# Expert routing in a macaron block: one ranking pass, an unrolled FFN and a transposed compaction

**Profile.** One profiled execution on the slowest core, in us unless ns is written; L12 is line 12 of the kernel. 1 busy time (PEld: TensorE's weight loads), 2 busy tenths in 40 slices (PEclk: granted clock), 3 DMA queues, 4 the chain that ended last, 5 costly groups with the idle time before them and its releaser, 6 DMA issues. The chain is left out here.

```text
span 1437.3 us, 21824 instructions
## 1 busy us (share of the span) xinstructions
PE 1149.3 (80%) x7692; PEld 688.4 (48%) x7692; DVE 769.0 (54%) x1448; ACT 861.2 (60%) x1142; POOL 360.5 (25%) x409
## 2 busy tenths in 40 slices
PE   3323999996559829999999999999958333999996
PEld 2222898895325413333333333333326222898895
DVE  6577777772578812343331313332228577777772
ACT  3301644542249729999999999999933301544542
POOL 0004366453100001212121212212100004466453
PEclk9655999998779958999999999999979655999998
DMA  7801444432626789070734437170034701444432
GB/s 234 276 0 30 110 107 120 109 85 26 194 73 222 183 191 184 8 97 14 95 44 62 64 41 90 19 98 11 9 108 139 263 1 29 110 107 120 108 85 27
DMA packets 87669, 139.99 MB, mean 97 GB/s; under 512 B 9088, under 2 KB 63232, under 8 KB 84224
## 3 DMA queue, kind: packets, MB, share of 16 engines
q1 hardware_dynamic: 75296, 122.09, 35.3%
q0 software_dynamic: 12288, 16.79, 6.6%
HBM read 92.38 MB, written 46.40 MB: 97 GB/s over the span
## 5 line engine op out<-in xcount | busy, mean ns | idle before, releaser
L1284 ACT ACTIVATE probs<-psum 128x1024 f32<-128x1024 f32 (+3 forms) x640 | 509.5, 994 | 19.2 <-PE psum L1386 16.8
L1401 PE MATMUL psum<-probs,v_ones 128*32 128x512 f32 (+3 forms) x2560 | 303.6, 547 | 0.6 <-ACT probs L1284 0.6
L1386 PE MATMUL psum<-q_rows,k_rows 49*128 49x512 f32 (+3 forms) x1280 | 252.3, 450 | 16.7 <-ACT probs L1284 10.6
L1386 PEld LDWEIGHTS psum<-q_rows,k_rows 49*128 49x128 f32 x1280 | 115.6, 186 | 288.6 <-ACT probs L1284 267.3
L1194 POOL TENSOR_SCALAR_AFFINE_SELECT probs<-probs 128x256 f32<-128x256 f32 x256 | 103.3, 410 | 570.2 <-ACT probs L1284 566.6
L1515 DVE LOAD_MASK_SELECT den<-psum x32 | 0.4, 14 | 368.9 <-PE psum L1401 368.9
L488 ACT ACTIVATE hT<-psum,b1T 128x512 f32<-128x512 f32 x128 | 87.7, 689 | 137.4 <-PE psum L636 137.2
L634 PE MATMUL psum<-weights_upper,hT_upper 128*128 128x256 f32 x512 | 152.9, 299 | 0.6
L635 PE MATMUL psum<-weights_rest,hT_upper 128*128 128x256 f32 x512 | 151.6, 296 | 0.0
L636 PE MATMUL psum<-weights_upper,hT_rest 128*128 128x256 f32 x512 | 151.5, 296 | 0.0
L419 POOL DMA_INDIRECT xg<-xn_dram,idx x64 | 95.7, 1496 | 165.9 <-DVE idx L811 134.1
(11 more groups left out here) (184 smaller groups left out, 1578.7 us busy)
## 6 DMA issues: line engine op xcount, KB each, us to landing
weights<-in_L_ffn_W_dram SPq DMA_DIRECT2D x32, 1024.0 KB, 6.7
qk_dram<-qk_parts SPq DMA_DIRECT2D x16, 1024.0 KB, 7.4
q_rows<-qk_dram SPq DMA_DIRECT2D x48, 256.0 KB
k_rows<-qk_dram SPq DMA_DIRECT2D x48, 256.0 KB
xn_dram<-weights SPq DMA_DIRECT2D x8, 1024.0 KB, 4.5
X<-in_L_attn_x_dram SPq DMA_DIRECT2D x4, 1024.0 KB, 9.6
x_dram<-X SPq DMA_DIRECT2D x1, 4096.0 KB
X<-x_dram SPq DMA_DIRECT2D x8, 512.0 KB, 8.7
```

What stands on the lines that cost most here:

```text
L1284: act.activation(pr_[:, n % RING_P, :, c0:BLK], src[:, n % RING_S, :, c0:BLK], ACT.Exp, scale=SCALE).then_inc(s["expd"], 1)
L1386: m = pe.matmul(ps[2 * (n % RING_S) + tl][:, c0:BLK], kr[rows, g % 2, pr, kt * P:(kt + 1) * P], qr[rows, g % 2, pr, q * BLK + c0:(q + 1) * ...
L1401: m = pe.matmul(ps[6 + blk % 2][32 * j:32 * j + 32, c0:BLK], va[:, b * TC + kt, (h0 + j) * VW:(h0 + j) * VW + 32], pr_[:, (n + j // 2) % R ...
```

**Timings so far.**

| what | value |
|---|---|
| median of 3 runs | 1437.27 us (1435.55 to 1439.28) |
| the profiled execution's own time | 1439.22 us |
| its span | 1437.3 us |
| mean granted TensorE clock | 0.883 of full |
| PE busy | 1149.3 us (80%) |
| ACT busy | 861.2 us (60%) |
| DVE busy | 769.0 us (54%) |
| POOL busy | 360.5 us (25%) |

**Task.**

```python
x = L0_attn_x                                                   # (2, 2048, 256) f32
x = x + 0.5 * ffn(layernorm(x))
x = x + attention(layernorm(x))                                 # 16 heads of 16, causal, RoPE
x = x + 0.5 * ffn(layernorm(x))

def ffn(x, Ws, bs, W1, b1, W2, b2):                             # N = 4096 rows, D = 256, E = 8, F = 1024
    k = int(N / E)                                              # 512
    route_prob = softmax(xf @ Ws + bs, axis=-1).T
    route_vals, routes = top_k(route_prob, k)                   # each expert picks its 512 rows
    xin = xf[routes]
    h = gelu(einsum('ekd,edf->ekf', xin, W1) + b1[:, None, :])
    out = (einsum('ekf,efd->ekd', h, W2) + b2[:, None, :]) * route_vals[..., None]
    return zeros((N, D)).at[routes.reshape(-1)].add(out.reshape(-1, D))
```

**Patch.**

- **Normalisation.** ScalarE normalises all blocks but one; VectorE only block 6 (`DVE_BLOCK`). The first FFN loads x in eight transfers of 512 KB, ahead of Ws.
- **Values.** ScalarE reorders the probabilities by expert (`per`) and writes value columns 0 to 3 right after the softmax. VectorE makes `rem` in round 3 and column 4 in round 6 of the threshold search.
- **Ranking.** One pass: masks above, at and below the threshold; column totals on TensorE, copied by ScalarE; one 512-column matmul within chunks and six of 128 columns between chunks. The rank at the threshold already contains the number of rows above it.
- **Places and values** are made for expert 0 first, then for the others; `mv` per expert, four small operations each, all on VectorE. `lo_f` becomes bf16.
- **Compaction.** Operands swapped: the 20 value columns are stationary, `hot` moves with 128 columns, the result is [20, 128]. VectorE copies it (`copy_slots`), and one f32 matmul by the constant `slot_map` turns it and adds the pieces (`slot_values`, inside `down` behind its first chunk). `idx` and `gate` have rings of four.
- **Experts.** All eight are written out. ScalarE makes the gathered rows' upper part. GpSimd's order of gathers and scatters stays.
- The constants grow by three tables and come in two transfers, with two more casts.

```diff
-hot = sb("hot", [P, 2, NC, P], BF16)
...
+per = sb("probs_by_expert", [P, E, NC])
...
+vals = sb("vals", [P, E, NC, NV], BF16)
...
+hi_f, lo_f = sb("hi_f", [P, E, NC]), sb("lo_f", [P, E, NC], BF16)
...
+hot = core.over("hot", xT, [P, 2, NC, P], BF16)
+flat = sb("flat_slots", [P, P])
...
+DVE_BLOCK = NB - 2
...
-            for c in range((2 * part + 1) * CPB, (2 * part + 2) * CPB):
-                act.activation(xn[:, c, :], X[:, c, :], ACT.Identity, bias=shift[:, c:c + 1],
...
+            for blk in (2 * part, 2 * part + 1):
+                if blk == DVE_BLOCK:
+                    continue
+                for c in range(blk * CPB, (blk + 1) * CPB):
+                    act.activation(xn[:, c, :], X[:, c, :], ACT.Identity, bias=shift[:, c:c + 1],
...
+        act.wait_ge(s["probs_ready"], START + 1)
+        act.copy(per[:, :, :], pr[:, :, :].rearrange("p c e -> p e c")).then_inc(s["by_expert"], 1)
+        act.copy(vals[:, :, :, 0], const["chunk"].unsqueeze(1).to_broadcast([P, E, NC])
+                 ).then_inc(s["values_act"], 1)
+        act.copy(vals[:, :, :, 1], const["row"].unsqueeze(2).to_broadcast([P, E, NC])
+                 ).then_inc(s["values_act"], 1)
+        act.wait_ge(s["by_expert"], START + 1)
+        act.copy(vals[:, :, :, 2], per[:, :, :]).then_inc(s["values_act"], 1)
+        act.wait_ge(s["values_dve"], START + 1)
+        act.copy(vals[:, :, :, 3], rem[:, :, :]).then_inc(s["values_act"], 1)
...
+        def gathered_upper(e):
...
+            for k in range(KC):
+                act.copy(xg_upper[:, k, :], turn[k][:, :]).then_inc(s["xT_hi"], 1)
...
+        act.copy(totals[:, :, :], totalp[:, :].rearrange("p (b n) -> p b n", b=4)
...
-        with pe.Fori(0, DIGITS) as i:
+        for i in range(DIGITS):
...
-        def ranks(out, m, done):
...
-            pe.matmul(out[:, 0:NC * E], before[:, :], flat, start=True, stop=False)
-            for d in range(1, NC):
-                x = pe.matmul(out[:, d * E:NC * E], ones[:, :], flat[:, 0:(NC - d) * E], start=False,
-                              stop=(d == NC - 1))
...
-        pe.wait_ge(s["masks_ready"], START + 2)
-        pe.matmul(turn[1][:, 0:NC * E], ones[:, :], gt[:, :, :].rearrange("p c e -> p (c e)"),
-                  start=True, stop=True)
-        ranks(rank, eq, s["eq_ranked"])
-        pe.wait_ge(s["sel_ready"], START + 1)
-        ranks(rank, sel, s["sel_ranked"])
...
+        for n in range(4):
+            if n == 2:
+                pe.wait_ge(s["masks_ready"], START + 2)
+            m = pe.matmul(totalp[:, n * P:(n + 1) * P], members[:, n * P:(n + 1) * P], ones[:, :],
+                          start=True, stop=True)
+        m.then_inc(s["totals_ready"], 1)
+        pe.matmul(rank[:, :], before[:, :], members[:, :], start=True, stop=False)
+        pe.wait_ge(s["totals_copied"], START + 1)
+        for n in range(4):
+            m = pe.matmul(rank[:, n * P:(n + 1) * P], totals[:, n, :], earlier[:, :], start=False,
+                          stop=False)
+            if n >= 2:
+                m = pe.matmul(rank[:, n * P:(n + 1) * P], totals[:, n - 2, :], mates[:, :], start=False,
+                              stop=(n == 3))
...
             for c in range(NC):
-                m = pe.matmul(slots[:, 0:SC * NV], hot[:, r, c, :],
-                              mv[:, bass.ds(c * E + e, 1), :, :].rearrange("p o a v -> p (o a v)"),
-                              start=(c == 0), stop=(c == NC - 1))
...
+                if c % (NC // 2) == 0:
+                    pe.wait_ge(s["onehot_ready"], START + 2 * e + c // (NC // 2) + 1)
+                m = pe.matmul(slots[0:SC * NV, P:2 * P], mv[:, e, c, :, :].rearrange("p a v -> p (a v)"),
+                              hot[:, e % 2, c, :], start=(c == 0), stop=(c == NC - 1))
...
+        def slot_values(e):
...
+            pe.matmul(slots[:, 0:2 * SC], flat[:, :], slot_map[:, :], start=True, stop=True
...
+            if i == 3:
+                dve.wait_ge(s["values_act"], START + 3)
+                dve.tensor_tensor(rem[:, :, :], per[:, :, :], vals[:, :, :, 2], ALU.subtract
+                                  ).then_inc(s["values_dve"], 1)
+            if i == 6:
+                dve.wait_ge(s["values_act"], START + 4)
+                dve.wait_ge(s["values_dve"], START + 1)
+                dve.tensor_tensor(vals[:, :, :, 4], rem[:, :, :], vals[:, :, :, 3], ALU.subtract
+                                  ).then_inc(s["values_dve"], 1)
...
-        seq.step(dve.tensor_tensor(less[:, :, :], rk, per(need), ALU.is_lt))
-        seq.step(dve.tensor_tensor(less[:, :, :], less[:, :, :], eq[:, :, :], ALU.mult))
-        dve.tensor_tensor(sel[:, :, :], less[:, :, :], gt[:, :, :], ALU.add).then_inc(s["sel_ready"], 1)
...
-        for a in range(SC):
-            seq.mark(dve.tensor_scalar(hot_hi[:, a, :], flat(hi_f), float(a), None, ALU.is_equal))
-        seq.wait()
-        seq.step(dve.tensor_scalar(lo_f[:, :, :], lo_f[:, :, :], -1.0, None, ALU.add))
...
-        for a in range(SC // 2):
-            spread_values(dve, a).then_inc(s["mv_ready"], 1)
...
+        dve.tensor_tensor(member[:, 0], per[:, :, :], limit, ALU.is_gt).then_inc(s["masks_ready"], 1)
+        dve.tensor_tensor(member[:, 1], per[:, :, :], limit, ALU.is_equal).then_inc(s["masks_ready"], 1)
+        seq.mark(dve.tensor_tensor(below[:, :, :], per[:, :, :], limit, ALU.is_lt))
...
+        def places(a, b):
...
+            dve.tensor_tensor(kept[:, :, a:b], ranks[:, :, a:b], member[:, :, a:b], ALU.mult
...
+            seq.step(dve.scalar_tensor_tensor(place[:, a:b], below[:, a:b], BIG, kept[:, 0, a:b], ALU.mult,
+                                              ALU.add))
+            seq.step(dve.tensor_tensor(pos_i[:, a:b], place[:, a:b], kept[:, 1, a:b], ALU.add))
+            seq.mark(dve.tensor_single_scalar(hi_i[:, a:b], pos_i[:, a:b], 7, ALU.arith_shift_right))
+            seq.step(dve.tensor_single_scalar(lo_i[:, a:b], pos_i[:, a:b], P - 1, ALU.bitwise_and))
+            seq.mark(dve.tensor_copy(hi_f[:, a:b], hi_i[:, a:b]))
+            seq.step(dve.tensor_copy(lo_f[:, a:b], lo_i[:, a:b]))
...
+        def values_of(e):
+            v, hi = vals[:, e, :, :], hi_f[:, e, :].unsqueeze(2).to_broadcast([P, NC, NV])
+            for a in range(SC):
+                m = dve.scalar_tensor_tensor(mv[:, e, :, a, :], hi, float(a), v, ALU.is_equal, ALU.mult)
+            m.then_inc(s["mv_ready"], 1)
...
-            dve.tensor_tensor(hot[:, r, c, :], iota[:, :].unsqueeze(1).to_broadcast([P, NC // 2, P]),
-                              lo_f[:, c, bass.ds(e, 1)].to_broadcast([P, NC // 2, P]),
+            dve.tensor_tensor(hot[:, e % 2, c, :], iota[:, :].unsqueeze(1).to_broadcast([P, NC // 2, P]),
+                              lo_f[:, e, c].unsqueeze(2).to_broadcast([P, NC // 2, P]),
...
+        def copy_slots(e):
...
+            dve.tensor_copy(flat[0:SC * NV, :], slots[0:SC * NV, P:2 * P]).then_inc(s["flat_ready"], 1)
...
+        def slot_numbers(e):
...
+            seq.mark(dve.tensor_copy(gate[:, e % NIDX, :], slots[:, SC:2 * SC]))
+            dve.tensor_copy(idx[:, e % NIDX, :], slots[:, 0:SC]).then_inc(s["idx_ready"], 1)
...
-            for k in range(KC):
-                dve.tensor_copy(xg_upper[:, k, :], turn[k][:, :]).then_inc(s["xT_hi"], 1)
...
+        dve.wait_ge(s["ranked"], START + 1)
+        places(0, 1)
+        dve.wait_ge(s["values_dve"], START + 2)
+        values_of(0)
+        one_hot(0, 0)
+        one_hot(0, 1)
+        copy_slots(0)
+        slot_numbers(0)
+        places(1, E)
+        values_of(1)
+        one_hot(1, 0)
+        one_hot(1, 1)
+        copy_slots(1)
+        slot_numbers(1)
+        split_w1(0)
+        values_of(2)
+        split_gathered(0)
+        split_w2(0)
...
+            output(e, 0)
+            if e + 1 < E:
+                split_w1(e + 1)
+            if e + 2 < E:
+                slot_numbers(e + 2)
+            output(e, 1)
+            if e + 1 < E:
+                split_w2(e + 1)
+            output(e, 2)
+            if e + 3 < E:
+                values_of(e + 3)
+            output(e, 3)
```

More of the change, by code:

```diff
@@ L162 @@
 _at = 0
-for _name, _n in (("ident", P), ("same", P), ("before", P), ("iota", P), ("chunk", NC), ("row", 1),
-                  ("digits", 3 * (DIGITS + 1)), ("marks", 3 * DIGITS), ("causal", P), ("heads", 32)):
+for _name, _n in (("ident", P), ("same", P), ("chunk", NC), ("row", 1), ("digits", 3 * (DIGITS + 1)),
+                  ("marks", 3 * DIGITS), ("slot_map", 2 * SC),
+                  ("before", P), ("iota", P), ("causal", P), ("earlier", P), ("mates", P), ("heads", 32)):
     COLS[_name] = (_at, _at + _n)
@@ L167, with slot_map @@
 NCONST = _at
+NKEPT = COLS["before"][0]
+def slot_map():
+    m = np.zeros((P, 2 * SC), np.float32)
+    for a in range(SC):
+        m[a * NV:(a + 1) * NV, a] = (P, 1.0, 0.0, 0.0, 0.0)
+        m[a * NV:(a + 1) * NV, SC + a] = (0.0, 0.0, 0.5, 0.5, 0.5)
+    return m
 def constants():
@@ L210, in layernorm_stats @@
```

(70 more changed lines are left out.)

371 lines of the change are left out of this document (156 added, 215 removed).

**Outcome.** The edit saved 3.5% of the run time.

The changed kernel takes 1386.45 us in the median of 4 runs (1385.3 to 1387.05), the kernel before 1437.43 on the same chip (4 runs, 1435.55 to 1439.28): a ratio of 0.9651, 95% interval 0.9638 to 0.9663. The forecast was 1391 within 1379 to 1408. The profiled execution of the changed kernel has a span of 1384.2 us against 1437.3 before, 53.1 less; the sum of the prediction had 46.8.

What follows compares the result with a forecast made beforehand. Bounds: one engine working at a time before each FFN's first product, TensorE in the expert loop. Terms -0.4 + 0.5 - 30.8 - 16.1 = -46.8 took 1439.2 to 1392.4 us; forecast median 1391, range 1379 to 1408.

Steps and rivals of the forecast that it cites:

- Masks to first product: Stage from the threshold masks to the first FFN product: 15.1 us less in the first FFN, 15.7 in the second.
- Loop: Expert loops of both FFNs: compaction -4.6, turning matmul +3.6, clock -15.1, together -16.1 us.
- the clock's fall: TensorE's lowered clock behind compactions, 1.37 us in each of 11 periods, taken as gone: -15.1 us.
- the compaction's term: 32 matmuls of 128 moving columns in 2.0 us against 2.38, in twelve periods: -4.6 us.
- slot_values: One more f32 matmul inside the down products: +0.3 us in each of twelve periods, +3.6 (0 to 7).
- Normalisation: Ahead of the searches, VectorE's operations moved to ScalarE: +1.5 us first FFN, -1.9 second, together -0.4 (-5 to +4).
- Search: Threshold search with value columns made in its rounds: +0.3 us per FFN, +0.5 in all (0 to +2).
- The clock still falls: Rival: in the expert loop the swapped compaction counts as little work, so +15.1 us stays: 1406; chance 0.17.
- Two elements a cycle: Rival: bf16 one-hots on VectorE take 1.2 instead of 2.25 us, -8 us: 1383; chance 0.08.
- GpSimd held up before the first product: Rival: each of four gather issues takes 3.2 to 3.5 us instead of 2.2, +4 per FFN: 1399; chance 0.12.
- GpSimd as the bound of the loop: Rival: eight indirect transfers take 30.4 us a period, more than TensorE's 25.7: 1445; chance 0.02.
- Values not hidden: Rival: ScalarE's value copies come late in all search rounds: at most +2 us, inside the range; no separate chance.

Runs made afterwards that it cites:

- unrolled: The kernel before with the loops over experts and search rounds written out, nothing else: 1400.45 us, ratio 0.9742.
- old_order: The changed kernel with the compaction's old operand order and its seven VectorE operations, without the turning matmul: 1360.88 us, ratio 0.9464.
- old_thrice: old_order with each compaction of the loop run three times over: 1380.34 us, ratio 0.9583.
- swap_only: The kernel before, loops kept, with the compaction's operands swapped and a turning matmul inside down: 1450.86 us, ratio 1.0079.
- half_norm: The changed kernel with normalisation divided as before, four operations of each part on VectorE and four on ScalarE: 1386.73 us, ratio 0.9639.
- old_order_b: The same kernel as old_order, run again: 1361.83 us, ratio 0.9470.
- values_late: The changed kernel with the value columns made behind the threshold search instead of in its rounds: 1389.95 us, ratio 0.9660.

**Why the prediction came out as it did.**

**Masks to first product: right.** Ranks read behind the first mask 2.80 and 2.81 (2.8 forecast); to the first one-hot 2.26 and 2.38 (2.15); to the row numbers 7.50 (7.6); to the first product 15.9 (16.1). unrolled, which keeps the two passes, has 44.56 and 43.55 for the stage, old_order 25.97 and 26.33: the gain is the new front's own. No run takes the parts of the front one by one; their shares are read from the timelines. That VectorE's queue and not the gathers would set the end held too: the rests begin at 1167.57 as VectorE comes to them. What stood between forecast and result in the whole is the rest of the table: attention 4.15, the normalisation 1.7, the search 0.4.

**Loop: the sum right (-16.5 against -16.1), its terms and its reason only in part.** The prediction says of the clock's fall: "I take it as gone, because the ranking passes, matmuls of 128 columns back to back, were granted full clock". The clock did stay up, but that sentence takes two things as one, 128 columns and "back to back", and the runs take them apart: unrolled and old_thrice keep the clock with 20 columns back to back, and swap_only keeps it with 128 columns and the pauses of the register operation. It falls in the kernel before alone, where 20 columns and the pauses come together. Either half of the change would have cured it. The step that missed is the compaction's term, -4.6 for the swap with the register operation's end inside it. It is two of opposite sign: writing the loops out shortens the compaction from 2.38 to 0.80 us, and the swap lengthens it again to 1.88. With clock and turning matmul, writing out is worth -36.0 in the loops and the swap +18.5. The table's -16.5 is 1.0 less than their difference, as the up products of expert 0, ahead of the first turning, took that much more. The sum came out because I priced the swapped compaction near what it took (2.0 forecast, 1.88 measured) and the other errors are small; the old order written out, the better choice by 18.5 us, had no place in it. There the prediction cites the Trainium skill (TensorE: Matmul & The Clock Gate, "Wait — 56ns, not 53.3ns?"), with 56 ns at 128 columns and a floor near 25 ns for few, from which it took the old order unrolled as the cheaper. By that rule, the runs agree: 0.81 us for 32 matmuls is 25 ns each, and 3.68 us for 64 of 128 columns is 57.5 ns each, nearer to its 56 than to my 63.

**slot_values: right.** +0.3 a period forecast, 0.35 measured (11.74 - 11.39, two kernels of one loop).

**Normalisation: mis-sized, and for a wrong reason.** -0.4 forecast, -2.1 in the table. In the first FFN ScalarE's round is 7.34 us (22.41 to 29.75), not 7.8, and the first without copies 5.42. half_norm shows that the old division ends VectorE's part 0.94 us earlier there and still begins the search 0.7 later, as the last transposes then take 1.5 us more at the lower level of the clock. In the second FFN the sum's reason, VectorE's four operations, is not shown: half_norm, with the old division, is 0.6 us shorter there than the changed kernel. The prediction had no term for the clock at the last transposes.

**Search: a little too dear.** +0.5 forecast, +0.06 measured: column 4 fits into its round.

**Attention: outside the sum.** -4.15 us, the largest part of what the sum missed. Its code is the same; its length is 690.8 to 695.5 in the thirteen profiles, and one kernel profiled twice (old_order, old_order_b) has 693.2 and 692.1, so a part of the 4.15 may be no more than the difference of two executions. In windows of its first 185.7 us, TensorE's mean granted clock is 0.81 in the kernel before and 0.83 in the changed one; behind them it is 0.99 in both. That the clock makes the difference is likely and wasn't tested.

**The rivals.** The clock still falls: no. Two elements a cycle: no, all 32 halves of the one-hot took 2.27 to 2.29 us for 2048 elements. The Trainium skill (VectorE: DVE Perf Modes, "The perf-mode tier table") has 1224 ns for a bf16 tensor_tensor of 2048. The same page ("Mode 2×_1P — pack two bf16 into one 32-bit read") has steps of one as the condition; the broadcast operand, whose step is zero, doesn't meet it, and the trace agrees with its 2.28 us. GpSimd held up before the first product: expert 0's four issues took 1.04 to 2.81 us in either FFN, not 3.2 to 3.5. GpSimd as the bound of the loop: not in the changed kernel, where TensorE never waits for gathered rows (the mean per transfer from which it would decide is 3.2 us by the prediction's own period of 25.7, 25.7 / 8, and not 3.4); swap_only shows that this mechanism, wait behind GpSimd included, is what the swap brings where the buffers stay two. Values not hidden: no (values_late).

**What to carry to other kernels.**

Price a swapped or reordered form against the cheapest form of the old one, written out, and not against the old one as the trace shows it: here the addresses from registers cost 1.58 us a compaction and the clock another 1.52 in eleven of twelve periods, and the gain from both hid that the swap was itself a loss of 18.5 us. When two parts of a change are credited with one gain, run each alone; here swap_only at +0.8% and unrolled at -2.6% told what the whole could not. A form that makes an index later needs its buffers counted again on every engine behind it.

**What the runs showed of the hardware.**

- 32 matmuls of 20 columns: 2.38 us with a register operation ahead of each, 0.81 without; 96 in 2.43. Of 128 columns: 1.88 for 32, 3.68 for 64, and 2.55 to 2.72 for 32 with the register operation.
- The granted clock fell behind 2.38 us of 20-column matmuls with pauses, in 11 of 12 periods, though TensorE shows no idle time there (2.39 of 2.40 us busy in the window from 176.50 to 178.90). It fell neither without the pauses nor with 128 columns.
- The same 16 transposes take 2.03 or 3.65 us by where the clock stands, and attention with unedited code differed by 4.7 us among thirteen profiles. Differences of under 5 us between two such kernels need stretches compared one by one, not totals.
- A VectorE comparison of 128x128 in bf16 against an f32 scalar per partition: one in some 0.165 us, so 16 of them are slower (2.69) than one of 2048 elements (2.28).
